# Four column-slab buffers, separate xn buffers for the first query group, plain first loads, and P transposed by DMA in a layer-norm, attention and quantized-FFN kernel

### Which function is being tuned?

```python
xn = layernorm(x)                       # x: [4, 4096, 2048] float32
K, Q, V = xn @ Wk.T, xn @ Wq.T, xn @ Wv.T            # 2048 wide
P = softmax(causal(Q @ K.T / sqrt(2048)))
attn = round((P @ V) * 1e4) / 1e4
xq, kq, bq = fake_quant(xn, rows), fake_quant(kernel, columns), fake_quant(bias)   # int8 grids
y = fake_quant(relu(xq @ kq + bq), rows)
out = x + attn + y
```

### What was edited?

- Slabs of the FFN kernel are taken in order 0 to 15 and loaded into four FR buffers instead of two (SLABS goes, FB says which); the first two are loaded earlier, twelve slabs instead of eight pass through nk_d, and the loads back into NK are spread otherwise. The second half of the first NXB block is loaded after slab 11 and not after slab 15.
- The first 3 MB of the weights come by plain DMAs from SyncE into RG and are cast by ScalarE and VectorE. Wq's later blocks are laid out and waited for in halves.
- The xn tiles of px0 have eight buffers of their own (XR0) and leave the ring of three. The second load of q waits for less and stands one ring load later.
- For n > 0 the spread of the other half's means (L293) stands two FFN units later.
- P is not transposed on TensorE and copied by VectorE any more: ScalarE, after each piece's exponential, waits for it and issues one or two DMA transposes from PB into PT.

```diff
+def piece_parts(g, t, j):
+
+    sl = piece_slots(g, t, j)
+    if sl == [0, 2]:
+        return [(0, 2, 2)]
+    if len(sl) == 6:
+        return [(0, 1, 4), (4, 2, 2)]
+    return [(0, 1, len(sl))]
...
-    for g, kind in ((0, 'S'), (1, 'S'), (0, 'X'), (2, 'S'), (1, 'X'), (3, 'S'), (2, 'X'), (3, 'X')):
+    for g, kind in ((0, 'S'), (1, 'S'), (2, 'S'), (1, 'X'), (3, 'S'), (2, 'X'), (3, 'X')):
...
-SLABS = [8, 9, 10, 11, 0, 1, 2, 3, 4, 5, 6, 7, 12, 13, 14, 15]
+FB = [2, 3, 0, 1] * 3 + [2, 1, 3, 1]
...
-    nk_d = dint("nk_d", [8, 128, 16, 128], I8)
+    nk_d = dint("nk_d", [12, 128, 16, 128], I8)
...
-        FR = [at(f"FR{i}", 96 + 8 * i, [E]) for i in range(2)]
+        FR = [at(f"FR{i}", o, [E]) for i, o in enumerate((96, 104, 32, 40))]
...
+        XR0 = [at(f"XR0{h}", 36 + 4 * h if h < 7 else 0, [8, 256], BF16) for h in range(8)]
...
                 for c in range(16):
-                    if c % 4 == 0:
+                    if c == 0:
+                        p.wait_ge(s_c0a, 1)
+                        p.wait_ge(s_c0d, 1)
+                    elif c == 2:
+                        p.wait_ge(s_c0d, 2)
+                    elif c % 4 == 0:
                         p.wait_ge(s_w0[c // 4], 48)
...
-                    if h == 0:
-                        p.wait_ge(s_wq[a], 32)
                     for t in range(4):
+                        if h == 0 and t % 2 == 0:
+                            p.wait_ge(s_wq[2 * a + t // 2], 16)
...
-                        for z in range(4 * k, min(4 * k + 4, 8)):
+                        for z in range(4 * k, min(4 * k + 4, 12)):
                             p.wait_ge(s_nkl[z], 16)
-                        if k >= 2:
+                        if k == 3:
                             for j in range(2):
-                                p.wait_ge(s_nkst[j], 32 if k == 2 else 128)
+                                p.wait_ge(s_nkst[j], 128)
...
-                    if k == 1 and i % 4 == 0:
+                    if i % 4 == 0 and k == (1 if i == 0 else 3):
                         spread_other_mu(n)
...
-                def transpose_piece(g, q):
-                    t, j = pieces(g)[q]
-                    x = P_BASE[g] + q
-                    p.wait_ge(s_ex, x + 1)
-                    if x >= 2:
-                        p.wait_ge(s_te, x - 1)
-                    else:
-                        p.wait_ge(s_u, 64)
-                    if x == 0:
-                        p.wait_ge(s_idb, 16)
-                    w = len(piece_slots(g, t, j))
-                    for m in range(w):
-                        i = p.transpose(psBf[:, 1024 * (4 + x % 2) + 128 * m:1024 * (4 + x % 2) + 128 * m + 128],
-                                        PB[x % 4][:, 128 * m:128 * m + 128], identb)
-                    i.then_inc(s_tp, 1)
...
                 def px(g):
-                    p.wait_ge(s_te, P_BASE[g + 1])
+                    for b in range(4):
+                        p.wait_ge(s_pt[b], 16 * pb_parts(b, g))
                     slots = px_slots(g)
                     for u in range(16):
                         x = 16 * g + u
-                        n = USE_IX[('X', g, u // 2)]
-                        if u % 2 == 0:
-                            p.wait_ge(s_rg[n % 3], 16 * (n // 3 + 1))
+                        if g == 0:
+                            xr = XR0[u // 2]
+                            p.wait_ge(s_x0[u // 2], 16)
+                        else:
+                            n = USE_IX[('X', g, u // 2)]
+                            xr = XR[n % 3]
+                            if u % 2 == 0:
+                                p.wait_ge(s_rg[n % 3], 16 * (n // 3 + 1))
...
-                        if g < 3:
-                            for q in range(pieces_due(g + 1, u), pieces_due(g + 1, u + 1)):
-                                transpose_piece(g + 1, q)
...
+                a.wait_ge(s_h0[0], 16)
+                a.activation(WK[:, 0, 0:2, :].rearrange("p c e -> p (c e)"), RG[0], AF.Copy).then_inc(s_c0a, 1)
...
                     if x >= 4:
-                        a.wait_ge(s_tp, x - 3)
+                        n = sum(len(piece_parts(h, tt, jj)) for h in range(g + 1) for r, (tt, jj) in enumerate(pieces(h))
+                                if (P_BASE[h] + r) % 4 == x % 4 and P_BASE[h] + r < x)
+                        a.wait_ge(s_pt[x % 4], 16 * n)
                     o = 256 * sr_off(g, t) + 1024 * j
                     a.activation(PB[x % 4][:, 0:w], SRall[:, o:o + w], AF.Exp, bias=TMP[:, 28 + t:29 + t],
                                  scale=SQ[:, i:i + 1], accum_out=LP[:, i, j:j + 1]).then_inc(s_ex, 1)
+                    a.wait_ge(s_ex, x + 1)
+                    if g == 1 and q == 0:
+                        for b in range(2):
+                            a.wait_ge(s_nyst[b], 128)
+                            a.wait_ge(s_xos[b], 256)
+                    m = 0
+                    for first, step, n in piece_parts(g, t, j):
+                        k = 8 * j + first
+                        a.dma_start_transpose(out=PT[g % 2][:, k:k + step * (n - 1) + 1:step, 128 * t:128 * t + 128],
+                                              in_=PB[x % 4][:, 128 * m:128 * m + 128 * n]).then_inc(s_pt[x % 4], 16)
+                        m += n
...
+                v.wait_ge(s_h0[1], 16)
+                v.tensor_copy(WQ0[:, 0:4, :].rearrange("p c e -> p (c e)"), RG[1]).then_inc(s_c0d, 1)
+                v.wait_ge(s_h0[2], 16)
+                v.tensor_copy(WK[:, 0, 2:4, :].rearrange("p c e -> p (c e)"), RG[2]).then_inc(s_c0d, 1)
...
-                for j in range(4):
-                    g.dma_start(out=WQ[0][:, 4 * j:4 * j + 4, :].rearrange("p c e -> p (c e)"),
-                                in_=wq[0][:, 4 * j:4 * j + 4, :].rearrange("p c e -> p (c e)")).then_inc(s_w0[j], 16)
+                for j in range(1, 4):
...
-                    for j in range(2):
-                        g.dma_start(out=WQ[q][:, 8 * j:8 * j + 8, :].rearrange("p c e -> p (c e)"),
-                                    in_=wq[q][:, 8 * j:8 * j + 8, :].rearrange("p c e -> p (c e)")).then_inc(s_wq[q], 16)
+                    for h in range(2):
+                        g.dma_start(out=WQ[q][:, h, :, :].rearrange("p c e -> p (c e)"),
+                                    in_=wq[q - 1, h].rearrange("p c e -> p (c e)")).then_inc(s_wq[2 * q + h], 16)
...
-                        g.wait_ge(s_nk, 15)
+                        g.wait_ge(s_nk, 11)
...
                 def nk_out(z):
-                    y = SLABS[z]
                     g.wait_ge(s_nk, z + 1)
-                    if y < 8:
-                        g.dma_start(out=nk_d[y], in_=NKS[z % 2]).then_inc(s_nkst[z % 2], 16)
-                    else:
-                        if z == 0:
-                            g.wait_ge(s_m, 64)
+                    if z < 12:
+                        g.dma_start(out=nk_d[z], in_=NKS[z % 2]).then_inc(s_nkst[z % 2], 16)
+                    else:
                         if z == 12:
                             g.wait_ge(s_q, 48)
                             g.wait_ge(s_xcs[0], 64)
-                        g.dma_start(out=NK[:, y, :, :], in_=NKS[z % 2]).then_inc(s_nkst[z % 2], 16)
-
-                def nk_load(y):
-                    z = SLABS.index(y)
+                        g.dma_start(out=NK[:, z, :, :], in_=NKS[z % 2]).then_inc(s_nkst[z % 2], 16)
+
+                def nk_load(z):
                     g.wait_ge(s_nkst[z % 2], 16 * (z // 2 + 1))
-                    g.wait_ge(s_q, 48 + y + 1)
-                    g.dma_start(out=NK[:, y, :, :], in_=nk_d[y]).then_inc(s_nkl[y], 16)
+                    if z < 8:
+                        g.wait_ge(s_q, 48 + z + 1)
+                    else:
+                        g.wait_ge(s_nk, 13 if z < 10 else 15)
+                    g.dma_start(out=NK[:, z, :, :], in_=nk_d[z]).then_inc(s_nkl[z], 16)
...
+                    if z == 10:
+                        nxb_load(0, 1)
                     if z == 12:
-                        for y in range(3):
+                        for y in (0, 1, 2, 8):
                             nk_load(y)
                     if z == 13:
-                        for y in range(3, 7):
+                        for y in (3, 4, 5, 9):
                             nk_load(y)
                     if z == 14:
-                        nk_load(7)
-                        nxb_load(0, 1)
-                for h in range(2):
-                    nxb_load(1, h)
+                        for y in (6, 7, 10, 11):
...
-                    if m in (5, 9):
+                    if m in (1, 5, 9):
...
                 def fk_load(z):
-                    if z < 2:
-                        sp.wait_ge(s_m, 64)
-                    else:
-                        sp.wait_ge(s_nk, z - 1)
-                    sp.dma_start(out=FR[z % 2], in_=fker[SLABS[z]].rearrange("p f c -> p (f c)")).then_inc(s_fl[z % 2], 16)
+                    b = FB[z]
+                    if b in FB[:z]:
```

(87 more changed lines are left out.)

15 lines of the change are left out of this document (6 added, 9 removed).

### What did one profiled run look like?

One profiled execution on the slowest core, in us unless ns is written; L12 is line 12 of the kernel. 1 busy time (PEld: TensorE's weight loads), 2 busy tenths in 40 slices (PEclk: granted clock), 3 DMA queues, 4 the chain that ended last, 5 costly groups with the idle time before them and its releaser, 6 DMA issues.

```text
span 1545.8 us, 18507 instructions; the slowest of 8 cores (1529.5 to 1545.8 us)
## 1 busy us (share of the span) xinstructions
PE 1413.3 (91%) x6830; PEld 672.6 (44%) x6945; DVE 630.0 (41%) x820; ACT 538.9 (35%) x602; POOL 147.8 (10%) x135
## 2 busy tenths in 40 slices
PE   5899999988897749799997979999999999999998
PEld 2344444443443324344443534554455544444443
DVE  0045865656562224666564514414332111043333
ACT  0245764444455542665411130230023110143333
POOL 3000001010110103264340000000000000000000
PEclk9999999999999879899998999999999999999999
DMA  9997787786755773697958495675566998459642
GB/s 145 172 220 189 230 237 218 223 254 231 218 176 185 231 262 109 238 323 257 302 187 279 137 280 184 203 256 187 184 208 219 317 328 303 183 159 309 223 172 91
DMA packets 94360, 341.20 MB, mean 221 GB/s; under 512 B 7712, under 2 KB 48960, under 8 KB 69440
## 3 DMA queue, kind: packets, MB, share of 16 engines
q1 hardware_dynamic: 33120, 245.58, 49.1%
q0 software_dynamic: 14000, 56.66, 14.4%
q10 hardware_dynamic: 47152, 37.77, 7.5%
HBM read 268.70 MB, written 77.61 MB: 224 GB/s over the span
## 4 chain that ended last, share of the span: by engine, by line
PE 73%; DMA 13%; ACT 6%; DVE 3%; issue 3%; POOL 0%; ACTq 0%; another core or an unknown queue 0%; DVEq 0%; SPq 0%; POOLq 0%
PE pspool L432 14%; PE pspool L413 14%; PE pspool L461 14%; PE pspool L365 12%; PE pspool L321 11%; PE pspool L341 5%; DMA FR<-fker 5%; DMA WQ<-wq 3%; ACT NKS L541 3%; DMA KR<-xcT_d 2%; DMA xn_d<-XN 1%; DMA NXB0b<-nxT_d 1%; DVE U L819 1%; ACT XN L498 1%; ACT XN L494 1%
## 5 line engine op out<-in xcount | busy, mean ns | idle before, releaser
L341 PE MATMUL pspool<-XC,M 128*128 128x512 bf16 x1002 | 238.0, 395 | 1.5 <-issue 0.4
L461 PE MATMUL pspool<-WV,PXB 128*128 128x512 bf16 x1003 | 220.1, 379 | 2.0 <-ACT PXS L640 0.9
L321 PE MATMUL pspool<-WK,WQ 128*128 128x512 bf16 x878 | 194.6, 381 | 6.7 <-DMA WQ<-wq 4.4
L413 PE MATMUL pspool<-KR,QBe 128*128 128x512 bf16 (+1 forms) x909 | 191.0, 370 | 6.8 <-DMA KR<-xcT_d 5.8
L341 PEld LDWEIGHTS pspool<-XC,M 128*128 128x128 bf16 x1024 | 103.2, 101 | 124.2 <-issue 19.2
L461 PEld LDWEIGHTS pspool<-WV,PXB 128*128 128x128 bf16 x1024 | 100.1, 98 | 121.9 <-issue 1.3
L432 PE MATMUL pspool<-PTb,XR 128*128 128x512 bf16 (+3 forms) x752 | 146.2, 352 | 0.7
L413 PEld LDWEIGHTS pspool<-KR,QBe 128*128 128x128 bf16 x928 | 91.1, 98 | 106.3 <-issue 8.1
L321 PEld LDWEIGHTS pspool<-WK,WQ 128*128 128x128 bf16 x896 | 88.0, 98 | 112.9 <-issue 8.9
L620 ACT ACTIVATE PB<-SRall,TMP,SQ 128x1024 bf16<-128x1024 f32 (+3 forms) x40 | 44.3, 1109 | 204.9 <-DVE TMP L854 192.3
L640 ACT ACTIVATE PXS<-pspool 128x512 bf16<-128x512 f32 x64 | 38.1, 595 | 212.2 <-PE pspool L432 180.6
(11 more groups left out here) (120 smaller groups left out, 1427.1 us busy)
## 6 DMA issues: line engine op xcount, KB each, us to landing
KR<-xcT_d SPq DMA_DIRECT2D x20, 2048.0 KB, 10.8
RG<-xo SPq DMA_DIRECT2D x16, 1024.0 KB, 8.4
xn_d<-XN ACTq DMA_DIRECT2D x32, 512.0 KB, 9.9
RG<-xoT SPq DMA_DIRECT2D x16, 1024.0 KB, 9.5
FR<-fker SPq DMA_DIRECT2D x16, 1024.0 KB, 6.3
RG<-xe SPq DMA_DIRECT2D x16, 1024.0 KB, 8.5
RG<-xeT SPq DMA_DIRECT2D x16, 1024.0 KB, 10.0
WS<-wv SPq DMA_DIRECT2D x16, 1024.0 KB, 16.6
```

The costliest lines, as they stand in the source:

```text
L321: i = p.matmul(bank(b), WQ[a][:, c, 128 * t:128 * t + 128], WK[:, h, c, 512 * n:512 * n + 512], start=(c == 0), stop=(c == 15))
L341: i = p.matmul(bank(b), Mt[k // 8][:, k % 8, c, :], XC[n % 2][:, c, :], start=(c == 0), stop=(c == 15))
L413: i = p.matmul(o, QB[g][:, c, 128 * t:128 * t + 128], mv, start=(c == 0), stop=(c == 15))
L461: j = p.matmul(bank(x % 8), PXB[g % 2][:, c, 128 * t:128 * t + 128], WV[:, k, c, :], start=(c == 0), stop=(c == 15))
```

### How fast was the old version?

| | |
|---|---|
| median of 3 runs | 1551.65 us (1550.71 to 1552.73) |
| the profiled execution's own time | 1547.36 us |
| span of its slowest core (core 4) | 1545.8 us |
| spans of the 8 cores | 1529.5 to 1545.8 us |
| busy on core 4: PE, DVE, ACT, POOL | 1413.3, 630.0, 538.9, 147.8 us |
| mean granted TensorE clock of core 4 | 0.968 |
| transposes of P on TensorE (L388) | 272 of 128x128, bf16 |
| PE's wait at L321 for DMA WQ<-wq | 4.4 us, once |
| PE's waits at L303 for DMA WK<-wk | 21.8 us, 4 times, the longest 16.4 |
| L341, q: 1024 weight loads, PE busy on its matmuls | 238.0 us |
| L461, output: 1024 weight loads, PE busy on its matmuls | 220.1 us |
| DMA queues' share of the 16 engines' span | 49.1% (SyncE), 14.4% (GpSimd), 7.5% (ScalarE) |

### Did it help?

Change in run time: +2.0%.

The changed kernel took 1595.75 us (median of 4 runs, 1575.18 to 1637.86) against 1552.19 us (1550.71 to 1554.16) for the kernel before. The ratio is 1.020, 95% interval 1.011 to 1.030: it is slower, by 1 to 3%. The profiled execution took 1575.18 us, with cores from 1537.9 to 1573.6 us.

A forecast was written before the change was run, and what follows sets the result against it. TensorE was taken to bound the kernel, busy 1413.3 of 1545.8 us. From 1552 us went 75 for waits, 15 for transposes and 22 for clock, giving 1440; 8 added for crowding and px delays made 1448 us, range 1424 to 1485.

The forecast's parts named there:

- TensorE's 272 transposes: On TensorE's path: the transposes of P take 0.89/16 us each, 15 us together, and all of that goes.
- crowded loads and delays of px: 8 us added for loads crowding into a shorter q stage and for DMA transposes delaying px.
- strongest way to slower: px2: 16 DMA transposes at 12 us of queues per full piece; px3 waits over 100 us; about 1565 us; slower 0.04.
- q stage: Transposes of slab maxima wait 39.0 us for VectorE; four buffers take the load off that path, so 31 us go.
- the residual: In q, 8 us of waiting kept, since VectorE and ScalarE must keep pace with every fourth unit.
- Wait ahead of the FFN: The FFN's first wait, 22.4 us for a load held to slab 15; issued after slab 11, 20 us go.
- FFN: Spread of means waited 10.8 us, some 7 go two units later; clock gives about 8 in FFN and scores together.
- Scores: Score stages waited 15.6 us for KR; with px0 out of the ring about 12 go.
- Start: About 5 us: the 4.4 us wait for Wq's second block, and plain loads perhaps starting a little sooner.
- Clock: Without the gaps TensorE's clock gives back 14 us in q and about 8 in FFN and scores: 22 us.

### Why was the prediction wrong?

The forecast was 1448 us, range 1424 to 1485, with a chance of 0.95 for faster. The kernel took 1595.75 us against 1552.19.

**The main cause: DMA transposes of P, run beside the loads of xn and issued by ScalarE, cost more than the rest of the change gains.** With TensorE doing the transposes again and all the rest of the change in place the kernel took 1520.22 us, 0.981 of the kernel before; with nothing but the DMA transposes added to the kernel before it took 1616.9 us, 1.045 of it. The cost lies in px0, px1 and px2, the products of P and xn of the first three query groups, beside which the next group's P is transposed: in the changed kernel they are 54.5 us longer than with TensorE's transposes.

**The step that failed.** The forecast took off 15 us for TensorE's 272 transposes and allowed 8 us for crowded loads and delays of px together. The measured term is +52 us in px0 to px2, instead of -15. It had named the transposes as its strongest way to slower, at about 1565 us: a full piece taking 12 us of the DMA queues instead of one or two, and px3 waiting over 100 us for P. That is near the measured time by luck, for neither happened. A full piece took some 2.8 us of the engines in px2 (an estimate: 34.0 us for 12,503 packets, 1,024 to a piece), and px3 took 101.5 us with either kernel. What was sized wrongly is the delay of px, within the 8 us: the transposes' issues stand in one in-order queue with the evictions of px, and beside the loads they are held there. Two parts of the loss are shown:

- *A transposing DMA beside other traffic holds the DMA engines.* Median packets are as quick as those of a plain copy, 18 ns for 256 bytes, but with other traffic some take from 0.5 to 5.6 us; 198 such in px2 of each core. The engines are then fully busy at 206 GB/s where the kernel before moved 258 with 0.78 of them. A plain copy of the same bytes in packets of the same size has none over 0.23 us, and px2 takes 77.8 us instead of 106.8. With the xn loads of px1 and px2 cut to 64 KB and the transposes kept, px2 takes 74.7 us, less than the 79.1 with TensorE's transposes: the saving that was forecast exists where nothing disturbs it. Whoever needs the engines waits: ScalarE in its issue (up to 17.5 us in px2, with the px evictions behind it in order), or, when VectorE evicts, TensorE for an xn load that takes 38 us. TensorE's clock follows: on the slowest core, where px2 took 117 us, it fell to 0.84 from 1.00, and the busy time is 82.9 us for the matmuls that took 73.6 at full clock with plain copies, so some 9 us there are the clock.
- *ScalarE's own serial work.* In px0, where a unit is only 8 short matmuls, the transposes cost 12 us even where none was held: added alone to the kernel before they took at most 1.91 us each to issue, and px0 went from 31.7 to 43.7 us. VectorE evicting brings px0 to 31.4 us. Plain copies leave 40.4 us against 28.9 with TensorE's transposes; there, however, one px store on each core took 5.5 to 8.7 us to issue instead of 0.33, by its size the larger part, and what held it is open. Of the 54.5 us lost in px0 to px2 plain copies leave 13; the other 41.5 go with the transposing kind.

The Trainium skill, page "Advanced Engine Details and Errata", section "X-Bar Transpose (TRN2)", says that transposing DMAs are as fast as regular ones. At the median the packets here agree, 18 ns for either kind; beside the xn loads the traces don't, and the measurement decides. The Trainium skill, page "DMA: Bandwidth & Descriptors", section "Issuing engines are not separate DMA queues", says that transfers from all issuing engines share the same 16 DMA engines. The trace agrees: beside ScalarE's transposes the 12 KB packets of SyncE's xn loads took 6.8 us at the 99th percentile in px2, against 1.7 us beside plain copies.

Point by point on the rest:

- *q stage, right in kind, 10 us short.* 31 us of waiting for the slabs' maxima and 14 us of clock were forecast to go. The wait fell from 39.0 to 16.8 us, so 22 went: the residual, put at 8 us, is twice that. The clock rose from 0.93 to 0.97, and the 1024 matmuls of q took 229.6 us instead of 238.0, so some 8 to 9 us came back and not 14. From the first weight load of q to its last product it is 35 us less (286.0 to 251.3).
- *Wait ahead of the FFN, right.* 20 us were forecast to go with the late load of the first NXB block; 16 went (20.4 to 4.0).
- *FFN, wrong.* 7 us at the spread of the other half's means and a part of 8 us of clock were to go; the stage is 14 us longer (238.5 to 252.1). On the profiled core the 10.8 us at the spread went, but 26.6 us came, for slabs of NK, the next NXB block and the copy of the means, waits that the kernel before did not have; the clock of the stage went from 0.97 to 0.95. It is longer in each of the five kernels measured with this part of the change, at 248.1 to 261.9 us. Putting the second NXB load and VectorE's row scales (which the change had also moved, behind the FFN tile's maximum) back where they were brought a wait of 20.9 us elsewhere, and the stage took 256.1 us against 248.1. Loads, stores and the row statistics that crowd there are the candidates; this stays open.
- *Scores, half right.* The KR wait went from 15.6 to 1.3 us, but QBo, now loaded one place later, is waited for 8.5 us; s0/s1 and s2 together gained 2 us and not 12.
- *Start, wrong by its neighbour.* The first pass of Wq.T Wk is 4.9 us shorter and the wait of 4.4 us for the second block of Wq is gone, about the 5 forecast, but the other passes are 8.0 longer, where TensorE waits 10.4 us for the eviction of M.
- *Clock, right in direction.* It follows the waiting: 0.97 in q, where waits went; 0.84 in px2, where they came. Of the 22 us forecast some 9 came back in q, and none in the FFN.

Against the forecast the px stages are off by 67 us, the FFN with the wait ahead of it by 25, q and the scores by 10 each, and the start by 8. The stages, as medians of the cores, lengthened by 14 us in sum. The rest of the distance to 1595.75 us is spread: px2 took 95.2 us on one core and 118.2 on another, the slowest core counts, and the changed kernel's four runs reach from 1575.18 to 1637.86 us, where those of the kernel before lie within 4 us.

### What carries over to other kernels?

Price a DMA that transposes by what runs beside it, and not by its bytes: test it alone and with the loads of its stage, and look for a fully busy DMA row with fewer GB/s. Don't put DMAs that can hold an issue ahead of PSUM evictions in one in-order queue; but moving the evictions alone only shows the next waiter. Even unheld, an issue and the wait for its source are work of the evicting engine: compare them with the time of one unit. And when stages are cut at their first instruction, the wait for a stage's first operands stands in the row of the stage before; split it off before a forecast is judged by the rows, as here with the 20.4 us between q and the FFN.

### What did the runs show of the hardware?

- Of 34,816 transposing 256-byte packets per core 1% took over 500 ns, up to 5.6 us, and they hold 30% of the packets' time; plain packets of the same size stay below 0.23 us.
- The stalls reach the others: a 12 KB packet of an xn load in px2 took 6.8 us at the 99th percentile in the changed kernel and 1.7 us with plain copies; the medians are alike, 0.47 us.
- The issue of a transpose on ScalarE's queue took 1.2 us at the least, that of a plain copy of as many packets 0.6 us, and that of a px store 0.33 us. A plain issue can be held too: with plain copies beside it one px store in px0 took 5.5 to 8.7 us to issue on each core.
